# Cross-attention with two chained softmaxes: where the shifted scores stand on TensorE, and VectorE's order after it

## Chip, cores and metric

The kernel runs on all 8 cores of one Trainium2 chip. Each core takes 4 of the 32 batches; nothing is exchanged between cores. The metric is device time in microseconds of the slowest core, the median over runs. TensorE does the matmuls and transposes, VectorE, ScalarE and GpSimd the work between them, SyncE issues the DMAs. In the views they are PE (PEld for its weight loads), DVE, ACT, POOL and SP.

## What is computed

For each batch of 128 tokens with 320 features and 8 heads of 40:

```python
query = x @ Wq;  keyt = enc @ Wk;  valt = enc @ Wv          # enc: the first 124 context rows
hs     = mha(query, keyt, valt)                              # attention A
ca_q1  = einsum('btc,th->bch', ca, Wq_ca)[:, indices, :]     # ca: the last 4 context rows
ca_hs1 = mha(ca_q1, x, x)                                    # attention B
ca_hs2 = mha(ca_hs1 @ Wq, ca @ Wk_ca, ca @ Wv_ca)            # attention C, 4 keys
out    = (hs + ca_hs2) @ Wout + b_out + x
```

## The kernel before, in words

Every engine has its own instruction stream, written out by hand, and waits on semaphores. `B` is 4. On TensorE (lines 708 to 787) there is a start, then a loop over `b` = 0, 1, 2 (lines 723 to 760), then a last batch, `b` = 3, written out by itself (lines 763 to 787). VectorE has the same division: the loop is at lines 1192 to 1253, the last batch behind it. ScalarE's loop is at lines 921 to 953, GpSimd's at 447 to 455.

In one pass for batch `b`, TensorE makes the scores of attention B that are used for the maxima (`scores_B`, L570), the values of batch `b` (`project_values`, L464 to L467), applies the probabilities of attention A of batch `b-1` (`apply_probs_A`, L656, 2 times 20 matmuls), makes the scores of attention A (`scores_A`, L631, 16 matmuls of 64 rows), turns the maxima of B with an identity (`transpose_maxima`, L577), projects the queries of `b+1` (`project_queries`, L464 to L467, 8 matmuls of 352 columns in three chunks of 3, 3 and 2), makes the shifted scores of B (`shifted_scores_B`, L588, 8 matmuls), turns the output of A (`transpose_hs`, L669 to L672) and the probabilities of C (`transpose_probs_C`, L620) of `b-1`, turns the shifted scores of A of the first slot (`transpose_scores_A`, L640), applies the probabilities of B (`apply_probs_B`, L601), turns the queries of `b+1` (`transpose_queries`, L528), and goes on with the second slot of A, the output projection of `b-1` (L689 to L705) and the scores of C (L609).

VectorE stands in between at these places, each with a semaphore:

- `max_B` (L1044 on 512 columns) reads what `scores_B` left. `high_maxima` (L1056, a cast of 8 columns from SBUF to SBUF) and `low_maxima` (L1060, a subtraction with both inputs in SBUF) make `max_parts`, which `transpose_maxima` waits for (`max_split`).
- `fill_queries` (L1066) waits for `transpose_maxima` and writes `c_full`, which `shifted_scores_B` waits for (`c_filled`).
- `sums_A`, `normalise_A` (L1090, L1095) make `hs` of `b-1`, which `transpose_hs` waits for.
- `add_shares_C`, `max_C`, `shift_C` (L1121, L1126, L1130), then ScalarE's `exp_C` (L891), then `add_probs_C`, `invert_sums_C`, `normalise_C` (L1135, L1139, L1145) are one chain, each waiting for the one ahead. It ends in `p3n`, which `transpose_probs_C` waits for (line 614). `normalise_C` has both inputs, `p3` and `rec3`, in SBUF.
- `max_A` and `shift_A` (L1044 on 496 columns, L1077), once for each slot, wait for `scores_A`. `key_residue` and `low_key_part` (L1014, L1019) split the key part of the queries of `b+1` together with ScalarE.

ScalarE's order in one pass is: values of `b` (`v_hi`, `v_nat`), `exp_C` of `b-1`, `middle_values` (`v_mid`), `exp_B` twice (L847), `high_key_parts`, `round_hs`, `middle_key_parts`, `copy_q`, `place_key_parts` (which `transpose_queries` waits for), `copy_probs_C`, `exp_A` and the rest. GpSimd subtracts from SBUF to SBUF: `v_res` after `v_nat` (L420), `v_lo` after `v_mid` (L423), then `xb` (L430), and later `p_lo` and `x_l`.

Where `b` is 0 the pieces of `b-1` are missing on every engine, and TensorE has `last_rows(1, ...)`, `keys_behind_wq()` (L550) and `project_keys` besides. SyncE's DMAs are in a fixed order of their own; the change moves none of them.

The bodies that the change moves past each other on TensorE are:

```python
def transpose_maxima(b):
    pe.wait_ge(s.max_split, b + 1)
    wait(pe, s.weighted, b)
    mm(m.b_bank[:, 384:512], m.max_parts[...], m.ident_bf[:, :], ...).then_inc(s.maxT_made, 1)
def shifted_scores_B(b):
    pe.wait_ge(s.c_filled, b + 1)
```

Of the kernel before, what the change touches and what calls it, by code (L numbers as in the profile page):

```python
# [29 lines left out]
NX, NC = 3, 2  # L30
# [267 lines left out]
def xattn_kernel(nc, x, xT, cT, c_rows, caT, wq, wk, wv, wkca, wvca, wqT, wout, bias, const, out, vw_parts):  # L298
# [3 lines left out]
    with ctx:  # L302
        m = tensors(nc, ctx)
# [154 lines left out]
        def _(pe):  # L458
# [11 lines left out]
            def project_queries(b, chunks):  # L470

                if 0 in chunks:
                    pe.wait_ge(s.x_low, b + 1)
                    pe.wait_ge(s.x_split, b + 1)
                    wait(pe, s.v_copied, b)
                last = split_chain(m.r0[:, 0:H + HT], lambda k: m.x_h[:, b, k, :], lambda k: m.x_l[:, b, k, :],
                                   m.wq_h, m.wq_l, NX, chunks)
                if NX - 1 in chunks:
                    last.then_inc(s.qm_made, 1)
# [94 lines left out]
# [3 lines that stand above are left out]
                mm(m.b_bank[:, 384:512], m.max_parts[:, :, :].rearrange("p u d -> p (u d)"), m.ident_bf[:, :],  # L577
                   start=True, stop=True).then_inc(s.maxT_made, 1)

            def shifted_scores_B(b):  # L580

                pe.wait_ge(s.c_filled, b + 1)
                for u in range(2):
                    wait(pe, s.p_hi_made, 2 * (b - 1) + u + 1)
                    if b == 0:
                        pe.wait_ge(s.k_copied, u + 1)
                    for ch in range(PAIRS):
                        last = mm(m.t_bank[u][:, ch * S:(ch + 1) * S], m.m_st[slot_rows(u), b % 2, ch, :],  # L588
                                  m.c_full[slot_rows(u), :], start=True, stop=True)
                    last.then_inc(s.tB_made, 1)  # L590
# [31 lines left out]
            def scores_A(b, slots):  # L622

                pe.wait_ge(s.qT_copied, b + 1)
                pe.wait_ge(s.k_copied, 2 * (b // 2) + 2)
                at = (b % 2) * S
                for ch in range(PAIRS):
                    for u in slots:
                        if ch == 0:
                            pe.wait_ge(s.maxB_made, 2 * b + u + 1)  # L630
                        last = mm(m.s_bank[u][:, ch * SE:(ch + 1) * SE], m.qT[slot_rows(u), b % 2, ch, :],  # L631
                                  m.kT[slot_rows(u), b // 2, ch, at:at + SE], start=True, stop=True)
                        if ch == PAIRS - 1:
                            last.then_inc(s.sA_made, 1)
# [9 lines left out]
            def apply_probs_A(b, u):  # L644
                pe.wait_ge(s.p_split, 2 * b + u + 1)
                if u == 0:
                    pe.wait_ge(s.v_split, b + 1)
                    wait(pe, s.hs_made, b)
                    wait(pe, s.p3T_split, min(b, B - 2))
                    if b == 0:  # L650
                        pe.wait_ge(s.vw_split, 1)
                pairs = ((m.p_hi, m.v_hi), (m.p_hi, m.v_mid), (m.p_hi, m.v_lo), (m.p_lo, m.v_hi), (m.p_lo, m.v_mid))
                for ch in range(PAIRS):
                    h = 2 * ch + u
                    for n, (p, val) in enumerate(pairs):
                        last = mm(m.a_bank[:, h * (D + 1):(h + 1) * (D + 1)], p[0:SE, u, ch, :],  # L656
                                  val[0:SE, b % 2, h, :], start=(n == 0), stop=(n == len(pairs) - 1))
                last.then_inc(s.pvA_made, 1)
# [64 lines left out]
            for b in range(B - 1):  # L723
                scores_B(b)
                if b == 0:
                    last_rows(0, m.wkca, m.a_bank)
                project_values(b)
                if b > 0:
                    apply_probs_A(b - 1, 0)
                    apply_probs_A(b - 1, 1)  # L730
                scores_A(b, range(2))
                transpose_maxima(b)
                if b == 0:
                    last_rows(1, m.wvca, m.r1)
                    shifted_scores_B(b)
                    keys_behind_wq()
                project_queries(b + 1, range(0, 1))
                if b > 0:
                    shifted_scores_B(b)
                project_queries(b + 1, range(1, NX))  # L740
                if b > 0:
                    transpose_hs(b - 1)
                    transpose_probs_C(b - 1)
                transpose_scores_A(b, 0)
                if b == 0:
                    pe.wait_ge(s.kv2_masked, 2 * NX)
                    project_keys(1, 0, m.r1)
                apply_probs_B(b)
                transpose_queries(b + 1)
                transpose_scores_A(b, 1)  # L750
                if b == 0:
                    values_through_wout()
                else:
                    put_out_high(b - 1)
                    put_out_low(b - 1)
                    put_out_C(b - 1)
                scores_C(b)
                if b == 1:
                    pe.wait_ge(s.y_added, 1)
                    project_keys(1, 1, m.r1)  # L760


            b = B - 1
# [208 lines left out]
        def _(dve):  # L972
# [73 lines left out]
            def max_B(b, u):  # L1046
                find_max(m.s_bank[u][:, :].rearrange("p (c k) -> p c k", c=PAIRS), m.maxB[:, u, :],
                         s.sB_made, s.maxB_made, 2 * b + u + 1)
# [70 lines left out]
            def add_shares_C(b):  # L1119
                dve.wait_ge(s.weighted, b + 1)  # L1120
                v.tensor_reduce(m.s3[:, :], m.shares[:, :, :].rearrange("p h n -> p n h"), AX.X, ALU.add  # L1121
                                ).then_inc(s.s3_made, 1)
# [73 lines left out]
            for b in range(B - 1):  # L1196
                before = b > 0

                if before:
                    weigh_shares_C(b - 1)  # L1200
                max_B(b, 1)
                if before:
                    add_shares_C(b - 1)
                    max_C(b - 1)
                high_maxima(b)
                if before:
                    shift_C(b - 1)
                    sums_A(b - 1)
                low_maxima(b)
                if before:  # L1210
                    normalise_A(b - 1)
                    add_probs_C(b - 1)
                if b == 0:
                    mask_last_rows(0, m.a_bank, m.k2blk)
                if before:
                    fill_queries(b)
                max_A(b, 0)
                if before:
                    invert_sums_C(b - 1)
                else:  # L1220
                    fill_queries(b)
                shift_A(b, 0)
                if before:
                    normalise_C(b - 1)
                if before:
                    key_residue(b + 1)
                max_A(b, 1)
                if before:
                    low_key_part(b + 1)
                shift_A(b, 1)  # L1230
                if b == 0:
                    mask_last_rows(1, m.r1, m.v2blk)
                    dve.wait_ge(s.g_zeroed, 1)
                    v.tensor_copy(m.g[:, :, :, :, HT].rearrange("p b c j -> p (b c) j"),
                                  m.const[:, SUM_ROW:SUM_ROW + 2].unsqueeze(1).to_broadcast([128, B * PAIRS, 2])
                                  ).then_inc(s.g_placed, 1)
                    stack_queries(1)
                    low_v2()
                    key_residue(b + 1)
                    low_weights(m.wout, m.wout_h, m.wout_l, NX, s.wout_rounded, s.wout_split)  # L1240
                    low_key_part(b + 1)
                if before:
                    low_hs(b - 1)
                    low_probs_C(b - 1)
                stack_keys(b + 1)
                if before:
                    add_residual(b - 1)
                else:
                    dve.wait_ge(s.vw_rounded, 1)
                    v.tensor_tensor(m.vw_l[:, :], m.a_bank[:, 0:H], m.vw_h[:, :], ALU.subtract).then_inc(s.vw_split, 1)  # L1250
                sums_C(b)
                max_B(b + 1, 0)


            b = B - 1
# [117 lines left out]
```

## Time and profile before

| | |
|---|---|
| time, median of 3 runs | 76.65 us (76.49 to 77.18) |
| span of the slowest core in the profiled execution (core 7) | 74.6 us |
| spans of the 8 cores | 73.3 to 74.6 us |
| PE busy | 67.0 us, 90% |
| DVE, ACT, POOL busy | 51.0, 41.3, 26.6 us |

The span runs from the first to the last instruction of a core. The profiled execution's own time is this span with what lies around it: against the median that is 76.65 - 74.6 = 2.05 us. Times inside the profile count from the start of the span. PE's busy time counts matmuls with modelled ends that overlap each other, so for PE the starts are what is to be read: the time from one start to the next is what an instruction costs its queue.

### The profile page before, as it was taken

How to read it: one execution, taken by the hardware profiler on the slowest of the kernel's cores; microseconds unless marked ns; L12 is line 12 of the kernel's file. 1: busy time of each engine (PE TensorE's matmuls, PEld its weight loads, DVE VectorE, ACT ScalarE, POOL GpSimd, SP SyncE). 2: the span in 40 equal slices, each digit the busy share in tenths (PEclk: the TensorE clock that was granted, in tenths of full speed). 3: DMA queues.
4: the chain of work that ended last, by engine and by line, in shares of the span. 5: the costliest groups of instructions: out<-in, count | busy, mean ns of one | idle time of the engine just before them, and what ended most of it. 6: DMA issues, size and time to landing. Idle time of an engine off the chain costs nothing.

```text
span 74.6 us, 1743 instructions; the slowest of 8 cores (73.3 to 74.6 us)
## 1 busy us (share of the span) xinstructions
PE 67.0 (90%) x629; PEld 54.3 (73%) x629; DVE 51.0 (68%) x142; ACT 41.3 (55%) x98; POOL 26.6 (36%) x45
## 2 busy tenths in 40 slices
PE   4955846999999999999999999999999999998950
PEld 1303516998897899977977998987798998795730
DVE  3051559288499968318997951999883989979860
ACT  6332357735067809994457992636895438941400
POOL 5991000003229500188462089057047059200000
PEclk9999999999999999999999999999999999999998
DMA  0958999999992000004243002000000200000013
GB/s 3 249 89 194 319 233 234 336 360 301 251 352 101 4 0 0 0 0 174 55 113 110 0 0 97 0 0 0 0 0 9 88 4 0 0 9 0 0 43 133
DMA packets 4448, 7.20 MB, mean 97 GB/s; under 512 B 744, under 2 KB 2920, under 8 KB 4440
## 3 DMA queue, kind: packets, MB, share of 16 engines
q1 hardware_dynamic: 4440, 7.09, 33.1%
q8 instruction: 5, 0.08, 0.5%
q14 instruction: 3, 0.02, 0.1%
HBM read 6.11 MB, written 0.98 MB: 95 GB/s over the span
## 4 chain that ended last, share of the span: by engine, by line
PE 75%; DMA 10%; DVE 5%; SPq 3%; ACT 1%; issue 1%
DMA wk<-in_wk 10%; PE s_bank L631 7%; PE b_bank L550 6%; PE r L464 6%; PE b_bank L601 6%; PE t_bank L640 5%; PE a_bank L656 4%; PE b_bank L609 4%; PE r L465 4%; PE r L528 4%; PE r L467 2%; PE a_bank L561 2%; PE t_bank L588 2%; PE a_bank L540 2%; PE s_bank L570 2%; SPq L336 2%
## 5 line engine op out<-in xcount | busy, mean ns | idle before, releaser
L436 POOL TENSOR_TENSOR p_lo<-pA,p_hi 124x512 f16<-124x512 f32 x6 | 7.0, 1163 | 12.8 <-ACT p_hi L855 12.1
L1044 DVE TENSOR_REDUCE maxB<-s_bank 128x4 f32<-128x512 f32 x8 | 5.3, 686 | 2.0 <-PE s_bank L570 1.8
L410 POOL TENSOR_TENSOR x_l<-xT,x_h 128x256 fp32r<-128x256 f32 x3 | 2.2, 730 | 12.2 <-ACT x_h L792 12.0
L1044 DVE TENSOR_REDUCE maxA<-s_bank 128x4 f32<-128x496 f32 x8 | 5.3, 667 | 1.1 <-PE s_bank L631 1.0
L631 PE MATMUL s_bank<-kT,qT 64*128 64x124 f32 x64 | 5.7, 284 | 0.0
L1077 DVE TENSOR_TENSOR shift<-s_bank,maxA 128x496 f32<-128x496 f32 x8 | 5.4, 671 | 0.0
L847 ACT ACTIVATE pB<-t_bank 128x512 f32<-128x512 f32 x8 | 4.3, 593 | 1.6 <-PE t_bank L588 1.6
L1025 DVE SCALAR_TENSOR_TENSOR m_st<-r,const 128x512 bf16<-128x512 f32 x4 | 3.0, 752 | 3.0 <-PE r L528 3.0
L631 PEld LDWEIGHTS s_bank<-kT,qT 64*128 64x128 f32 x64 | 4.8, 187 | 0.3 <-issue 0.2
L852 ACT ACTIVATE pA<-t_bank 124x512 f32<-124x512 f32 x8 | 4.8, 597 | 0.3 <-PE t_bank L640 0.3
L420 POOL TENSOR_TENSOR v_res<-v_nat,v_hi 124x320 f32<-124x320 f32 x4 | 3.1, 771 | 5.1 <-ACT v_nat L792 5.0
L640 PE MATMUL t_bank<-ident,shift 128*124 128x128 f32 x32 | 4.9, 276 | 0.0
L855 ACT ACTIVATE p_hi<-t_bank 124x512 f16<-124x512 f32 x8 | 4.8, 600 | 0.0
L710 PE MATMUL s_bank<-warm 128*128 128x512 bf16 x8 | 3.6, 631 | 1.0 <-DVE warm L974 1.0
L601 PE MATMUL b_bank<-pB,x 128*64 128x128 f32 x64 | 4.4, 279 | 0.0
L656 PE MATMUL a_bank<-v_hi,p_hi 124*128 124x41 bf16 x32 | 4.4, 182 | 0.0
L656 PE MATMUL a_bank<-v_mid,p_lo 124*128 124x41 bf16 x32 | 4.3, 181 | 0.0
L656 PE MATMUL a_bank<-v_hi,p_lo 124*128 124x41 bf16 x32 | 4.3, 180 | 0.0
L656 PE MATMUL a_bank<-v_lo,p_hi 124*128 124x41 bf16 x32 | 4.3, 180 | 0.0
L656 PE MATMUL a_bank<-v_mid,p_hi 124*128 124x41 bf16 x32 | 4.3, 181 | 0.0
L423 POOL TENSOR_TENSOR v_lo<-v_res,v_mid 124x320 bf16<-124x320 f32 x4 | 3.3, 825 | 2.8 <-ACT v_mid L792 2.8
L550 PE MATMUL b_bank<-k2blk,wqT 128*128 128x128 f32 (+1 forms) x24 | 4.3, 308 | 0.0
(191 smaller groups left out, 217.1 us busy)
## 6 DMA issues: line engine op xcount, KB each, us to landing
x<-in_x SPq DMA_DIRECT2D x4, 256.0 KB, 10.5
xT<-in_xT SPq DMA_DIRECT2D x4, 192.0 KB, 9.0
wqT<-in_wqT SPq DMA_DIRECT2D x1, 768.0 KB, 9.3
out<-y SPq DMA_DIRECT2D x4, 160.0 KB, 1.8
wq<-in_wq SPq DMA_DIRECT2D x3, 176.0 KB, 5.3
cT<-in_cT SPq DMA_DIRECT2D x2, 256.0 KB, 8.8
wout<-in_wout SPq DMA_DIRECT2D x1, 480.0 KB, 10.2
vw<-vw_parts SPq DMA_DIRECT2D x3, 160.0 KB, 3.7
```

Source lines behind the costliest of these rows:

```text
L436: g.tensor_tensor(m.p_lo[0:SE, u, :, :], m.pA[0:SE, u, :, :], m.p_hi[0:SE, u, :, :], ALU.subtract).then_inc(s.p_split, 1)
L464: mm(dst, act_h(k), w_h[:, k, :], start=(k == 0), stop=False)
L550: last = mm(m.b_bank[:, ch * 128:(ch + 1) * 128], m.wqT[chunk_rows(j), j, ch * 128:(ch + 1) * 128], m.k2blk[chunk_rows(j), j, :], start=(j ...
L601: last = mm(m.b_bank[slot_rows(u), ch * S:(ch + 1) * S], m.x[:, b, 2 * ch + u, :], m.pB[:, u, ch, :], start=True, stop=True)
L631: last = mm(m.s_bank[u][:, ch * SE:(ch + 1) * SE], m.qT[slot_rows(u), b % 2, ch, :], m.kT[slot_rows(u), b // 2, ch, at:at + SE], start=Tru ...
L640: last = nc.tensor.transpose(m.t_bank[u][0:SE, ch * S:(ch + 1) * S], m.shift[:, u, ch, :], m.ident[:, :])
L656: last = mm(m.a_bank[:, h * (D + 1):(h + 1) * (D + 1)], p[0:SE, u, ch, :], val[0:SE, b % 2, h, :], start=(n == 0), stop=(n == len(pairs) - 1))
L847: nc.scalar.activation(m.pB[:, u, :, :], blocks(m.t_bank[u], S, PAIRS), ACT.Exp).then_inc(s.expB_made, 1)
L852: nc.scalar.activation(m.pA[0:SE, u, :, :], blocks(m.t_bank[u], SE, PAIRS), ACT.Exp).then_inc(s.expA_made, 1)
L855: nc.scalar.activation(m.p_hi[0:SE, u, :, :], blocks(m.t_bank[u], SE, PAIRS), ACT.Exp).then_inc(s.p_hi_made, 1)
L1044: v.tensor_reduce(dst, scores, AX.X, ALU.max).then_inc(sem, 1)
L1077: v.tensor_tensor(m.shift[:, u, :, :], scores_of_A(u), over(m.maxA[:, u, :], SE), ALU.subtract).then_inc(s.shifted, 1)
```

## The change

On TensorE, in the loop, `transpose_maxima(b)` moves ahead of `scores_A`, `shifted_scores_B(b)` stands directly behind `scores_A` for every `b`, and `project_queries(b + 1)` is one piece of eight matmuls. On VectorE, in the loop, the two operations on the maxima and `fill_queries` come first; the operations of attention C on batch `b-1` come behind them and between those of A. No operation is added or taken away. ScalarE, GpSimd, SyncE and the last batch are unchanged.

```diff
                 if b > 0:
                     apply_probs_A(b - 1, 0)
                     apply_probs_A(b - 1, 1)
+                transpose_maxima(b)
                 scores_A(b, range(2))
-                transpose_maxima(b)
+                shifted_scores_B(b)
                 if b == 0:
                     last_rows(1, m.wvca, m.r1)
-                    shifted_scores_B(b)
                     keys_behind_wq()
-                project_queries(b + 1, range(0, 1))
-                if b > 0:
-                    shifted_scores_B(b)
-                project_queries(b + 1, range(1, NX))
+                project_queries(b + 1, range(NX))
...
                 if before:
                     weigh_shares_C(b - 1)
                 max_B(b, 1)
+                high_maxima(b)
+                low_maxima(b)
                 if before:
+                    sums_A(b - 1)
+                fill_queries(b)
+                if before:
+                    normalise_A(b - 1)
                     add_shares_C(b - 1)
                     max_C(b - 1)
-                high_maxima(b)
+                else:
+                    mask_last_rows(0, m.a_bank, m.k2blk)
+                max_A(b, 0)
                 if before:
                     shift_C(b - 1)
-                    sums_A(b - 1)
-                low_maxima(b)
+                shift_A(b, 0)
                 if before:
-                    normalise_A(b - 1)
                     add_probs_C(b - 1)
-                if b == 0:
-                    mask_last_rows(0, m.a_bank, m.k2blk)
-                if before:
-                    fill_queries(b)
-                max_A(b, 0)
+                max_A(b, 1)
                 if before:
                     invert_sums_C(b - 1)
-                else:
-                    fill_queries(b)
-                shift_A(b, 0)
-                if before:
                     normalise_C(b - 1)
-                if before:
                     key_residue(b + 1)
-                max_A(b, 1)
+                shift_A(b, 1)
                 if before:
                     low_key_part(b + 1)
-                shift_A(b, 1)
```

## Rows read from the trace of the kernel before

**Rows 1.** The chain that ended last, shares of the span by engine.

```profile
PE 75%; DMA 10%; DVE 5%; SPq 3%; ACT 1%; issue 1%
```

**Rows 2.** The same chain in order of time (start, us, what): one projection matmul.

```profile
39.05 0.16 PE r L467
```

**Rows 3.** Timeline of PE, core 7, pass b = 1 (start, us, engine, line).

```profile
36.26 1.16 PE L631 MATMUL s_bank<-kT,qT 64*128 64x124 f32 x16
37.35 0.23 PE L577 MATMUL b_bank<-ident_bf,max_parts 128*128 128x128 bf16 x1
37.44 0.40 PE L464 MATMUL r<-wq_h,x_h 128*128 128x352 f32 x1
...
38.13 0.41 PE L588 MATMUL t_bank<-c_full,m_st 64*128 64x128 bf16 x8
...
39.38 0.38 PE L669 MATMUL r<-ident,hs 128*128 128x128 f32 x2
...
40.16 0.31 PE L620 MATMUL a_bank<-ident,p3n 128*96 128x128 f32 x1
...
41.87 0.66 PE L528 MATMUL r<-ident,q_nat 128*128 128x128 f32 x4
```

**Rows 4.** Timeline of DVE, core 7, pass b = 1.

```profile
35.36 0.68 DVE L1044 TENSOR_REDUCE maxB<-s_bank 128x4 f32<-128x512 f32 x1
35.96 0.58 DVE L1121 TENSOR_REDUCE s<-shares 128x32 f32<-128x256 f32 x1
...
36.67 0.37 DVE L1056 CAST max_parts<-maxB 128x8 bf16<-128x8 f32 x1
...
37.17 0.11 DVE L1060 TENSOR_TENSOR max_parts<-maxB,max_parts 128x8 bf16<-128x8 f32 x1
37.29 0.49 DVE L1095 TENSOR_TENSOR hs<-a_bank,recA 128x320 f32<-128x320 f32 x1
...
37.79 0.28 DVE L1066 TENSOR_TENSOR c_full<-b_bank,c_st 128x128 bf16<-128x128 f32 x1
37.98 0.67 DVE L1044 TENSOR_REDUCE maxA<-s_bank 128x4 f32<-128x496 f32 x1
38.56 0.20 DVE L1139 RECIPROCAL rec<-sum 128x8 f32<-128x8 f32 x1
38.69 0.67 DVE L1077 TENSOR_TENSOR shift<-s_bank,maxA 128x496 f32<-128x496 f32 x1
39.28 0.39 DVE L1145 TENSOR_TENSOR p3n<-p,rec 128x96 f32<-128x96 f32 x1
```

**Rows 5.** Timeline of DVE, core 7, last batch, where two of these stand elsewhere.

```profile
59.12 0.17 DVE L1056 CAST max_parts<-maxB 128x8 bf16<-128x8 f32 x1
...
64.29 0.26 DVE L1145 TENSOR_TENSOR p3n<-p,rec 128x96 f32<-128x96 f32 x1
```

**Rows 6.** Timeline of ACT, core 7, pass b = 1.

```profile
37.30 0.46 ACT L792 ACTIVATE v_mid<-v_res 124x320 bf16<-124x320 f32 x1
38.56 1.09 ACT L847 ACTIVATE pB<-t_bank 128x512 f32<-128x512 f32 x2 [0.80 <-PE t_bank L588]
...
41.16 0.36 ACT L792 ACTIVATE q_nat<-m_parts 128x192 f32<-128x192 bf16 x1
```

**Rows 7.** Timeline of POOL, core 7, pass b = 1.

```profile
36.25 0.76 POOL L420 TENSOR_TENSOR v_res<-v_nat,v_hi 124x320 f32<-124x320 f32 x1 [0.93 <-ACT v_nat L792]
...
38.68 0.87 POOL L430 TENSOR_TENSOR xb<-x,bias 128x320 f32<-128x320 f32 x1
```

**Rows 8.** Timelines of POOL and DVE, core 2, pass b = 0.

```profile
22.38 1.13 POOL L420 TENSOR_TENSOR v_res<-v_nat,v_hi 124x320 f32<-124x320 f32 x1
...
22.46 0.18 DVE L1234 COPY g<-const 128x32 f32<-128x32 f32 x1
```

**Rows 9.** The same two instructions on core 7.

```profile
23.54 0.79 POOL L420 TENSOR_TENSOR v_res<-v_nat,v_hi 124x320 f32<-124x320 f32 x1
...
23.71 0.66 DVE L1234 COPY g<-const 128x32 f32<-128x32 f32 x1
```

## Prediction

> **What bounds the kernel now.** Read first the chain that ended last: three quarters of it is TensorE [rows 1]. So look next at TensorE's timeline, at starts and not at busy time. From about 12 us to 64 us one PE instruction follows the other; what moves a PE start in a loop pass moves the end by as much, unless a later wait swallows it. The third view is VectorE's timeline beside it, for the two places where PE takes something from VectorE in the changed stretch: `c_full` ahead of L588, and `p3n` ahead of L620. Of the first the reader sees a small real wait: `c_full` ends at 37.79 + 0.28 = 38.07 [rows 4], L588 starts at 38.13 [rows 3]. Of the second he sees cover: `p3n` ends at 39.28 + 0.39 = 39.67, L620 starts at 40.16, 0.49 later [rows 3, 4]. The change rearranges who is early at these two. The pattern stands twice, in the passes b = 1 and b = 2; b = 1 is worked out.
>
> **What lies around the span.** The sums are made against the profiled execution, whose span of 74.6 us with the 2.05 us around it stands at the median of 76.65. I add the differences to 76.65.
>
> **Part 1: the maxima come first, and PE waits for them.** VectorE's `max_B` ends at 35.36 + 0.68 = 36.04 [rows 4]. In the new order the cast follows at 36.08 for 0.17, as in the last batch where it also stands directly behind [rows 5], and `low_maxima` at 36.28 for 0.11 (its row of b = 1) to 0.17 (as long as the cast) [rows 4, 5]. I take the longer: 36.45. From the end of a VectorE result to PE's start are 0.06 (38.07 to 38.13, above), so `transpose_maxima` starts at 36.50. PE could have taken it at about 36.2, since L631 started at 36.26 [rows 3]. The new wait is 0.3 us; behind it in PE's queue stands everything.
>
> **Part 2: what PE saves.** Behind the transpose the next matmul starts 0.09 to 0.10 later (37.35 to 37.44), so `scores_A` starts at 36.60 in place of 36.26. It takes 1.09 to the next start (36.26 to 37.35): 37.69. From the start of L588 to that of L669 were 1.25 (38.13 to 39.38), with five projection matmuls in it; now there are eight, three more at 0.16 [rows 2]: 37.69 + 1.25 + 0.48 = 39.42 in place of 39.38 [rows 3]. So the gains (no wait for `c_full`, one change fewer between kinds of matmul) give back 0.30 of the 0.34 that were lost. L588 itself has nothing to wait for: `c_full` starts after the transpose (36.50 + 0.23 + 0.04 = 36.77) and is ready at 37.05, 0.6 early. From L669 to L620 are 0.78 (39.38 to 40.16): PE arrives at L620 at 40.20, 0.04 later than before.
>
> **Part 3: `p3n` is late.** This is what decides. VectorE works in order. From the start of `c_full` to the end of `p3n` it had 39.67 - 37.79 = 1.88 us, because the sum of the shares, the maximum, the shift and the normalising of `hs` were already done while it waited for TensorE, and the second `max_A` came behind. In the new order all of these stand between, and the second `max_A` too. By start to start [rows 4]: `fill_queries` 0.19 (37.79 to 37.98); `normalise_A` and `add_probs_C` 0.50 (37.29 to 37.79); `add_shares_C` and `max_C` 0.71 (35.96 to 36.67); the first `max_A` with a small operation behind it, until its result can be used, 0.71 (37.98 to 38.69; `shift_C` takes the place that the reciprocal had); `shift_A` 0.59 (38.69 to 39.28); the second `max_A` 0.58 (37.98 to 38.56); the reciprocal 0.20 and 0.04 until its result is used; `p3n` 0.26 where nothing holds it [rows 5]. Sum 3.78: `p3n` is ready at 36.77 + 3.78 = 40.55, L620 starts at 40.61. PE arrives at 40.20: a new wait of 0.41. `scores_A` doesn't hold VectorE: its first half is there at 37.7 to 37.8, and `max_A` is reached at 36.77 + 0.19 + 0.41 + 0.71 = 38.08. ScalarE's `exp_C` (0.2) lies beside `shift_A` (0.59).
>
> L620 moves from 40.16 to 40.61: **0.45 us for each of two passes**, 0.90 together. Bounds: 0.37 with the short `low_maxima` and small overlaps, 0.60 if `p3n` takes the 0.39 that it took in b = 1 [rows 4].
>
> **Part 4: what follows later costs nothing, and why.** `exp_C` waits for `shift_C`, which ends at about 38.85 and no longer at 37.1, and ScalarE holds `v_mid` and both `exp_B` behind it. `v_mid` starts at 39.0, not 37.30; the two `exp_B` at 39.4, not 38.56, to 40.5 [rows 6]. ScalarE had 0.80 idle there, so its later work moves by 0.4 to 0.8 only. The next that PE needs of it is `q_nat` from L792: it ended at 41.52 [rows 6] and L528 starts at 41.87 [rows 3]. It now ends at 41.9 to 42.0 (behind `low_key_part`, which itself stands behind the second `shift_A`), while L528 comes at 41.87 + 0.45 = 42.32. The cover is 0.3 to 0.4; were it gone, each 0.1 would cost 0.2 in all. `hs` is ready at 37.5 for an L669 at 39.42. The output projection needs `o_l` from VectorE about 43.2 and has it at 42.3.
>
> In the pass b = 0 nothing of batch b-1 exists; `max_parts` is ready before PE comes to it, and `k2blk`, now made behind `fill_queries`, is ready 1.5 us before `keys_behind_wq`. I take 0, between -0.1 and +0.1. The last batch is unchanged and starts from the same distances. No DMA moves. Sum: 76.65 + 0.90 = 77.55, forecast 77.6.
>
> **Rivals.** (a) *GpSimd holds `low_maxima`.* In b = 1 the cast of the maxima took 0.37 and ended at 37.04, just behind GpSimd's `v_res` (36.25 + 0.76 = 37.01), against 0.17 with GpSimd idle [rows 4, 5, 7]; `p3n` took 0.39 and ended 0.12 behind `xb` (39.55), against 0.26 [rows 4, 5, 7]. So these wait for a GpSimd operation that is under way. `low_maxima` would start at 36.28 and `v_res` at 36.25: if `v_res` holds it, it ends at 37.05, 0.6 later, PE idles for 0.9, and all behind shifts: 1.05 for each pass, 76.65 + 2.1 = 78.75. Against it: on core 2 the copy of `g` started 0.08 behind `v_res`, took only 0.18, and it was `v_res` that was long (1.13) [rows 8]; on core 7, 0.17 behind, the copy was held (0.66) [rows 9]. At a distance of 0.03 VectorE should get through.
> The Trainium skill (SBUF — State Buffer, on the engines' ports) says that a VectorE instruction with two SBUF inputs and a GpSimd instruction that reads SBUF exclude each other for the whole instruction and that whoever issues first wins. By that rule, taken with the starts as recorded, this rival would be the forecast, at its 78.75. Core 2's rows show a win for the one with the later recorded start.
>
> (b) *`p3n` is held by `xb`.* `xb` comes 1.38 behind `v_mid` (37.30 to 38.68) [rows 6, 7], so at 40.4, and `p3n` starts at 40.29, 0.1 ahead. If `xb` were first, `p3n` would end 0.12 behind it, at 41.4, and L620 start 0.85 later still: 1.30 for each pass, 79.25. It decides only if `xb` starts over 0.1 earlier than `p3n`.
>
> (c) *Not slower: `p3n` is in time.* If VectorE's row of operations between `c_full` and `p3n` takes under 3.37 and not 3.78, L620 finds its input, and each pass ends 0.04 late: 76.7. If the maxima were also ready at 36.2, PE would gain the 0.3 of the first wait as well: 0.26 gained a pass, 76.1. For it speaks that PE's work is the bound and gets shorter by the wait for `c_full`. Against it, all the prices are of the same operations on the same sizes, and VectorE has no idle time in between that could shrink. This is also what comes out if the wait moved to a place that I have not found cover for in the profile.
>
> **How the numbers follow.** Forecast 0.64, (a) 0.12, (b) 0.06, (c) 0.18. The forecast's own range is 77.3 to 77.9 (2 times 0.37 to 0.60, with 0.1 for b = 0). The range is to leave out no more than 2 in 10: 76.8 cuts the better half of (c), 78.8 holds (a) and leaves out (b). Over or under by 1% (0.77 us) is about what a measurement of this kernel can tell from no change; slower by that means over 77.42. The forecast lies just above: seven in ten of its 0.64, with all of (a) and (b), give slower 0.62; the rest of it and most of (c) give same 0.34; faster 0.04.
>
> **What the profile of the changed kernel would show.** Right: a wait of 0.2 to 0.35 ahead of L577 for `max_parts` in b = 1 and 2; L588 directly behind L631 without a wait; 1.7 from L588 to L669; a wait of 0.3 to 0.5 ahead of L620 for `p3n`, and none ahead of L528; the distance from L631's old place to L620 grown by 0.45; `v_res` long, not `low_maxima`. Wrong: `low_maxima` of 0.7 (rival a); `p3n` of 0.8 or more behind `xb` (b); no wait at L620 (c); or a wait at L528 or L601 for ScalarE, which would mean that the later `exp_C` was priced too low.

## The result and the profile after

| | before | after |
|---|---|---|
| median | 76.64 us (4 runs, 76.49 to 77.18) | 80.12 us (4 runs: 78.05, 78.46, 81.79, 81.91) |
| ratio | | 1.0183, interval 1.0105 to 1.0262 |
| one pass, L570 to the next L570, b = 1 and b = 2 | 12.31, 11.07 us | 13.34, 12.11 us |

The change makes the kernel slower. In two of its four runs two cores took some 2 to 5 us longer than the others and set the time; the ratio leaves these two runs out, and by it the time is 1.0183 times 76.64 = 78.04 us (77.44 to 78.65). The forecast was 77.6. The loop passes b = 1 and b = 2 grew by 1.03 and 1.04 us, 2.07 in all; the longer time of single cores lies elsewhere (experiment 5). The forecast had 0.90.

The spans of the profiled run show both effects (span, mean granted TensorE clock):

```profile
core 3: 74.6 us, clock 1.000
...
core 6: 80.0 us, clock 0.887
core 7: 76.0 us, clock 0.955
```

The sums below are read on core 7, which has only the first effect. The chain that ended last was taken from core 6:

```profile
PE 61%; DVE 17%; DMA 9%; issue 5%; SPq 3%; ACT 1%
```

Against [rows 1] VectorE's share grew from 5% to 17% (18% in the same chain on core 7): in places PE no longer follows itself but waits for VectorE. PE's timeline of core 7, b = 1, in the place of [rows 3]:

```profile
36.48 0.23 PE L577 MATMUL b_bank<-ident_bf,max_parts 128*128 128x128 bf16 x1 [0.77 <-DVE max_parts L1057]
36.64 1.16 PE L631 MATMUL s_bank<-kT,qT 64*128 64x124 f32 x16
37.63 0.40 PE L588 MATMUL t_bank<-c_full,m_st 64*128 64x128 bf16 x8
...
39.35 0.38 PE L669 MATMUL r<-ident,hs 128*128 128x128 f32 x2
...
40.58 0.31 PE L620 MATMUL a_bank<-ident,p3n 128*96 128x128 f32 x1 [0.37 <-DVE p3n L1142]
```

There are two waits: 0.77 for the maxima, where 0.3 was forecast, and 0.37 for `p3n`, where 0.41 was. L588 has none, and from it to L669 are 1.72 (forecast 1.73). VectorE's timeline of the same stretch, in the place of [rows 4], says why the first wait is so long:

```profile
34.74 0.68 DVE L1041 TENSOR_REDUCE maxB<-s_bank 128x4 f32<-128x512 f32 x1
35.45 0.17 DVE L1053 CAST max_parts<-maxB 128x8 bf16<-128x8 f32 x1
35.66 0.77 DVE L1057 TENSOR_TENSOR max_parts<-maxB,max_parts 128x8 bf16<-128x8 f32 x1
...
36.74 0.29 DVE L1063 TENSOR_TENSOR c_full<-b_bank,c_st 128x128 bf16<-128x128 f32 x1 [0.20 <-PE b_bank L577]
...
40.26 0.26 DVE L1142 TENSOR_TENSOR p3n<-p,rec 128x96 f32<-128x96 f32 x1
```

and GpSimd's, in the place of [rows 7]:

```profile
35.63 0.77 POOL L420 TENSOR_TENSOR v_res<-v_nat,v_hi 124x320 f32<-124x320 f32 x1 [0.92 <-ACT v_nat L789]
...
40.39 0.87 POOL L430 TENSOR_TENSOR xb<-x,bias 128x320 f32<-128x320 f32 x1
```

`low_maxima` works on 8 columns and took 0.77, from 35.66 to 36.43. `v_res` took its usual 0.77 and ended at 36.40. That is rival (a) as it was described, at the distance of 0.03 that it was described with.

### The profile page after: what moved, and what is told of

It reads as the page before. It is cut to its first block, busy times and chain, and to the rows that moved or that the text cites. A ratio compares the mean times of both kernels' runs of the same rounds, so it can differ in the third digit from the quotient of the medians.

```text
span 80.0 us, 1743 instructions; the slowest of 8 cores (74.6 to 80.0 us)
## 1 busy us (share of the span) xinstructions
PE 69.3 (87%) x629; PEld 57.0 (71%) x629; DVE 51.7 (65%) x142; ACT 41.0 (51%) x98; POOL 26.5 (33%) x45
## 4 chain that ended last, share of the span: by engine, by line
PE 61%; DVE 17%; DMA 9%; issue 5%; SPq 3%; ACT 1%
DMA wk<-in_wk 9%; PE b_bank L550 8%; PE b_bank L601 5%; PE t_bank L640 5%; PE s_bank L631 4%; PE b_bank L609 3%; PE r L528 3%; PE r L464 3%; DVE s L1118 2%; PE s_bank L570 2%; DVE max_parts L1057 2%; PE a_bank L561 2%; PE r L465 2%; DVE hs L1092 2%; PE a_bank L540 2%
## 5 line engine op out<-in xcount | busy, mean ns | idle before, releaser
L550 PE MATMUL b_bank<-k2blk,wqT 128*128 128x128 f32 (+1 forms) x24 | 6.1, 398 | 0.0
L888 ACT ACTIVATE p<-sh 128x32 f32<-128x32 f32 x4 | 0.9, 230 | 9.0 <-DVE sh L1127 9.0
L550 PEld LDWEIGHTS b_bank<-k2blk,wqT 128*128 128x128 f32 (+1 forms) x24 | 4.5, 254 | 1.3 <-issue 0.9
L601 PE MATMUL b_bank<-pB,x 128*64 128x128 f32 x64 | 4.4, 279 | 0.0
```

The source lines that it names most:

```text
L550: last = mm(m.b_bank[:, ch * 128:(ch + 1) * 128], m.wqT[chunk_rows(j), j, ch * 128:(ch + 1) * 128], m.k2blk[chunk_rows(j), j, :], start=(j ...
L601: last = mm(m.b_bank[slot_rows(u), ch * S:(ch + 1) * S], m.x[:, b, 2 * ch + u, :], m.pB[:, u, ch, :], start=True, stop=True)
```

## The experiments

The passes of each are from L570 to L570, the same on every core within a few hundredths; those of one core are given. "+" is the time from the start of L570. Before: L577 +3.36, L588 +4.14, L620 +6.17. After: L577 +3.10, L588 +4.25, L620 +7.20. "After" in a diff is the changed kernel.

**1. The meeting taken away.** `v_res` starts behind `low_maxima`.

```diff
 # after, split_values
                 pool.wait_ge(s.v_copied, b + 1)
+                pool.wait_ge(s.max_split, b + 1)
```

> The changed kernel, with GpSimd's v_res also waiting for max_split, so that it cannot run beside low_maxima. Theory L (v_res, which starts 0.03 ahead, holds low_maxima: it took 0.77 in the changed kernel): low_maxima takes 0.11 to 0.17, transpose_maxima starts 2.5 behind the first scores_B matmul and not 3.10, and each of the passes b = 1 and 2 is 0.6 shorter (13.34 to about 12.75); in all 1.2 us less than the changed kernel, about 77.0. Rival theory S (low_maxima is long for a reason of its own, the wait for the cast or its 8 columns of bf16): it still takes 0.7 and more, the passes stay at 13.3. The wait ahead of L620 stays at about 0.4 under both.

78.15 us (77.18 to 79.69), ratio 1.013 (1.0072 to 1.0187). The passes are 12.75 and 11.51, where the forecast's own terms give 12.31 + 0.45 = 12.76. VectorE and PE, core 7:

```profile
35.96 0.17 DVE L1058 TENSOR_TENSOR max_parts<-maxB,max_parts 128x8 bf16<-128x8 f32 x1
39.98 0.26 DVE L1143 TENSOR_TENSOR p3n<-p,rec 128x96 f32<-128x96 f32 x1
```

```profile
36.19 0.23 PE L578 MATMUL b_bank<-ident_bf,max_parts 128*128 128x128 bf16 x1 [0.18 <-DVE max_parts L1058]
...
40.29 0.31 PE L621 MATMUL a_bank<-ident,p3n 128*96 128x128 f32 x1 [0.36 <-DVE p3n L1143]
```

`low_maxima` takes 0.17, L578 comes at +2.51, and everything behind it is 0.59 earlier (L621 +6.61). So 0.59 of the 1.03 a pass is the meeting with `v_res`, and the wait for `p3n` is a second loss, untouched. The time was expected at about 77.0 and did not get there: by its ratio it is 1.013 times 76.54 = 77.54.

**2. The wait for `p3n` filled.** `transpose_probs_C` goes behind the four transposes that used to follow it.

```diff
 # after, TensorE's loop
                     transpose_hs(b - 1)
-                    transpose_probs_C(b - 1)
                 transpose_scores_A(b, 0)
...
+                if b > 0:
+                    transpose_probs_C(b - 1)
                 apply_probs_B(b)
```

> The changed kernel, with transpose_probs_C moved on TensorE behind transpose_scores_A of the first slot (0.53 of work). Theory P (p3n, late by the length of VectorE's row of operations, is the second wait): the wait of 0.39 disappears and nothing else comes late, each pass 0.4 shorter (13.34 to about 12.95), in all 0.8 us less, about 77.5. Rival theory Q (ScalarE, late by exp_C, would have stopped PE right behind, at apply_probs_B or transpose_queries): the wait shows up there instead and the passes stay above 13.2.

80.53 us (77.9 to 80.77). Three of its four runs had a core some 3 us longer than the rest, so there is no ratio, and the passes decide: 13.04 and 11.82. That is 0.30 and 0.29 less than after, between the two theories (12.95, and over 13.2), and not the whole wait. Part of it comes back ahead of L528 (core 0, PE and ACT):

```profile
41.37 1.09 PE L601 MATMUL b_bank<-pB,x 128*64 128x128 f32 x16
42.55 0.63 PE L528 MATMUL r<-ident,q_nat 128*128 128x128 f32 x4
```

```profile
42.04 0.36 ACT L790 ACTIVATE q_nat<-m_parts 128x192 f32<-128x192 bf16 x1
```

From L601 to L528 are 1.18, against 1.03 of before (41.87 in [rows 3], with L601 at 40.84): ScalarE's `q_nat`, at 42.40, is now what comes last.

**3. Both.** The two edits together.

> Both edits. If the two waits are independent links of one chain on TensorE, the savings add: 1.0 for each pass (13.34 to 12.35), the level of the kernel before, 76.6 to 76.8. If they share time (VectorE's late c_full is what makes p3n late), the sum is 0.6 to 0.8 for each pass, 77.0 and more.

77.01 us (76.3 to 79.63, 10 runs), ratio 1.0024 (0.9989 to 1.0059). Passes 12.45 and 11.22: 0.89 less than after, which is 0.59 + 0.30. The two losses are independent and add. 1.0 was expected; the difference is again ahead of L528 (1.17 from L601 on core 0, against 1.03 of before), so each pass stays 0.14 or 0.15 above before.

**4. The meeting avoided in VectorE's order.** The operation on the shares goes between the two on the maxima.

```diff
 # after, VectorE's loop
-                if before:
-                    weigh_shares_C(b - 1)
                 max_B(b, 1)
                 high_maxima(b)
+                if before:
+                    weigh_shares_C(b - 1)
                 low_maxima(b)
```

> The changed kernel with weigh_shares_C moved from ahead of the second max_B to between high_maxima and low_maxima, as the last batch has it. All of max_B, cast and low_maxima come earlier; low_maxima should start 0.05 to 0.1 ahead of v_res and not 0.03 behind it. Theory L with 'who starts first holds the other': low_maxima takes 0.16, transpose_maxima starts 2.4 behind scores_B, each pass 0.65 shorter (about 12.7), 76.9 in all. If GpSimd takes the lock ahead of its recorded start, low_maxima is still held (0.7) and the passes stay at 13.3.

The passes are 12.61 and 11.38, another 0.14 under those of the first experiment, since L577 comes at +2.39. The distance turned round (core 0, DVE and POOL):

```profile
36.09 0.15 DVE L1057 TENSOR_TENSOR max_parts<-maxB,max_parts 128x8 bf16<-128x8 f32 x1
```

```profile
36.19 0.77 POOL L420 TENSOR_TENSOR v_res<-v_nat,v_hi 124x320 f32<-124x320 f32 x1 [0.93 <-ACT v_nat L789]
```

With VectorE 0.10 ahead neither is longer than alone. The median is 79.72 us (76.52 to 80.2, 11 runs), since eight of the eleven had a core some 3 us longer. The ratio of the other three is 1.002 (0.9978 to 1.0062), less than the 0.61 us that the two passes are above before would give (1.008); with three runs this stays open, and the passes are what is read here.

**5. The first pass as before.** The extra 3 us lie in b = 0, where TensorE's order changed too.

```diff
 # after, TensorE's loop: for b = 0 the order of before
-                transpose_maxima(b)
-                scores_A(b, range(2))
-                shifted_scores_B(b)
                 if b == 0:
+                    scores_A(b, range(2))
+                    transpose_maxima(b)
                     last_rows(1, m.wvca, m.r1)
+                    shifted_scores_B(b)
+                else:
+                    transpose_maxima(b)
+                    scores_A(b, range(2))
+                    shifted_scores_B(b)
+                if b == 0:
                     keys_behind_wq()
```

> The changed kernel, with TensorE's order of the kernel before in the pass b = 0 alone (shifted_scores_B between last_rows and keys_behind_wq again, transpose_maxima behind scores_A). The passes b = 1 and 2 don't change: 13.34 and 12.11, and the time stays 1.9 to 2.1 above the kernel before. In the changed kernel the granted clock of two cores fell from 1.00 to 0.50 at about 24 us, during keys_behind_wq, which stood directly behind the twelve small matmuls of last_rows; in the kernel before it fell on none. Theory K (the order of TensorE's work in this pass decides): no core shows it here, in any execution. Rival theory R (it comes by chance, whatever the order): cores show it as often as with the changed kernel, in some half of the executions, 3.3 us longer.

78.43 us (77.94 to 78.9, 6 runs), ratio 1.0219 (1.0165 to 1.0273). Passes 13.34 and 12.11, as after, and none of the six runs had such a core. What happens in one is in the stretches of core 6 of the changed kernel (stretch, length, busy time and instructions of PE, PEld, DVE, ACT, POOL, then the granted clock, DMA share and GB/s):

```profile
22.00:24.00 2.00, 2.00 (x16) 1.70 (x15) 1.97 (x6) 0.26 (x1) 1.06 (x2) 1.00 0.14 47
24.00:26.00 2.00, 2.00 (x9) 1.44 (x8) 1.90 (x7) 1.75 (x5) 0.69 (x1) 0.58 0.02 4
26.00:28.00 2.00, 2.00 (x7) 1.55 (x8) 1.19 (x3) 0.19 (x1) 0.24 (x1) 0.50 0.00 0
```

and in its group of 24 matmuls of `keys_behind_wq`:

```profile
22.42 6.07 PE L550 MATMUL b_bank<-k2blk,wqT 128*128 128x128 f32 x24
```

The clock fell from 2.4 to 1.2 GHz while TensorE, by its busy time, was busy throughout (2.00 of 2.00 in every such stretch from 12 us on), and these matmuls took 6.07 instead of the 4.30 of before on the same core. From L570 to L570 the pass b = 0 took 20.50 there and 17.25 on core 0, which kept its clock.

**6. The two halves of the change by themselves.** TensorE's new order with VectorE's old one, and the reverse. Their diffs are the two halves of the change's own diff.

> TensorE's new order with VectorE's order of before. low_maxima is then ready at 3.3 behind scores_B (37.28 in the kernel before), so transpose_maxima, now ahead of scores_A, waits 1.1: starts at +3.35. Then all behind it is shifted: each pass about 0.9 longer than before (12.31 to 13.2), total about 78.4. If TensorE's new order by itself were the gain and VectorE's order the loss, the pass would be under 12.31.

> VectorE's new order with TensorE's order of before. transpose_maxima stands behind scores_A at +3.36; low_maxima may be held by v_res without harm (ready at +3.1). fill_queries runs at once, c_full is ready 0.1 to 0.2 earlier and the wait ahead of shifted_scores_B goes (-0.12), but the row of 3.78 to p3n starts at +3.63: L620 at +7.47 in place of +6.17, each pass 1.2 to 1.3 longer (13.5), total about 79.1. Rival: if p3n had cover left, the pass would be 12.2.

TensorE's half: 84.38 us (83.91 and 84.84), ratio 1.101. The pass b = 1 took 13.15, where 13.2 was expected, but the time is 6 us above the expected 78.4. All eight cores had the lower clock in b = 0, whose pass took about 23 us (17.30 before), in the profiled run; that is most of the 6 us. Here a wait stands ahead of it (core 0):

```profile
21.70 0.41 PE L588 MATMUL t_bank<-c_full,m_st 64*128 64x128 bf16 x8 [0.96 <-DVE c_full L1063]
...
23.37 7.07 PE L550 MATMUL b_bank<-k2blk,wqT 128*128 128x128 f32 x24
```

VectorE's half: 79.23 us (78.98 and 79.48), ratio 1.0339 (1.026 to 1.0418), passes 13.60 and 12.38. L620 comes at +7.46 and its wait is 1.29:

```profile
40.63 0.31 PE L620 MATMUL a_bank<-ident,p3n 128*96 128x128 f32 x1 [1.29 <-DVE p3n L1145]
```

`low_maxima` is held here too (0.76, 0.03 behind `v_res`), but costs nothing, since PE takes the maxima later. So VectorE's half alone costs more a pass than both halves (1.29 against 1.03), and TensorE's costs less in these two passes (0.84) but far more in b = 0. Against both halves with the meeting taken away (0.44, experiment 1) either is worse: the orders belong together, and neither half by itself would have been a gain.

**7. All repairs, and a third meeting.** Experiments 2, 4 and 5, and ScalarE makes `exp_C` behind both `exp_B`, so that nothing that PE waits for stands behind `exp_C`.

```diff
 # after with the edits of 2, 4 and 5; ScalarE's loop
-                if b > 0:
-                    exp_C(b - 1)
-                else:
+                if b == 0:
                     round_v2()
                 middle_values(b)
-                if b == 0:
-                    exp_B(0, 0)
-                    exp_B(0, 1)
+                exp_B(b, 0)
+                exp_B(b, 1)
                 if b > 0:
-                    exp_B(b, 0)
-                    exp_B(b, 1)
+                    exp_C(b - 1)
```

> The changed kernel with the repairs together: weigh_shares_C between high_maxima and low_maxima; transpose_probs_C behind transpose_scores_A of the first slot; ScalarE's exp_C behind both exp_B and not ahead of middle_values; the pass b = 0 of TensorE as before. By the chain: pass b = 1 was 12.61 with the first repair; the wait ahead of L620 (0.39) goes, and the one of 0.15 that came up ahead of transpose_queries in the run with both edits goes with the earlier ScalarE: 12.1 to 12.2, against 12.31 of the kernel before. In all 0.2 to 0.4 less than the kernel before, 76.2 to 76.4: ratio 0.995 to 0.998. If ScalarE's exp_C, now later, holds add_probs_C and with it p3n, the pass is 12.4 or more and the time equal or above.

A miss: 77.51 us (77.17 to 78.22), ratio 1.0123 (1.0071 to 1.0176), passes 12.80 and 11.55. The reason is in two rows of core 0 (DVE, POOL):

```profile
38.19 0.83 DVE L1129 TENSOR_TENSOR sh<-s,max 128x32 f32<-128x32 f32 x1
```

```profile
38.09 0.88 POOL L430 TENSOR_TENSOR xb<-x,bias 128x320 f32<-128x320 f32 x1
```

An earlier `v_mid` on ScalarE brings GpSimd's `v_lo` and `xb` forward by 1.8 us against experiment 4 (`xb` from +6.29 to +4.46), and `xb` now stands across `shift_C`, 0.10 ahead of it. `p3n` is late by 0.40 again.

**8. `xb` moved away, and ScalarE's order kept.** The first makes `xb` right behind GpSimd's part of `p_lo`; the second is experiments 2, 4 and 5 without the edit of ScalarE.

```diff
 # kernel of 7, GpSimd's loop
                     split_probs_A(b, 1)
+                    add_bias(b)
...
-                add_bias(b)
+                else:
+                    add_bias(b)
```

> The kernel of the run with all repairs, whose shift_C took 0.83 in place of 0.18, ending just behind GpSimd's xb (38.09 to 38.97), now with xb made right behind the second p_lo, where VectorE has nothing with two SBUF inputs. Theory L (exclusion between VectorE operations with two SBUF inputs and GpSimd operations that read SBUF): shift_C takes 0.18, p3n comes 0.6 earlier, the pass b = 1 goes from 12.80 to 12.2, under the 12.31 of the kernel before; in all 0.2 less than the kernel before, ratio 0.995 to 0.999. Rival: shift_C was long for its own reason (it waits for ScalarE or for max_C): still 0.8, pass 12.8, ratio 1.012.

> The same repairs as in the run with all of them, but ScalarE's order left as it was (exp_C ahead of v_mid), so that v_mid, v_lo and xb come late again and shift_C meets no GpSimd operation. The pass b = 1 is then 12.61 less the wait ahead of L620 and plus what comes up ahead of transpose_queries: 12.3 to 12.35, level with the kernel before (12.31); ratio 0.998 to 1.003. If it were 12.2 or less, ScalarE's order was never in the way.

The first misses too: 77.44 us, ratio 1.0104 (1.005 to 1.0158). In the loop `shift_C` is back at 0.18 and the pass b = 2 is 10.94, but b = 1 is 12.92. There the earlier `xb` pushed `x_h` and `v_res` back, onto the maxima (core 0, DVE, then POOL):

```profile
34.60 0.43 DVE L1057 CAST max_parts<-maxB 128x8 bf16<-128x8 f32 x1
...
35.28 0.62 DVE L1061 TENSOR_TENSOR max_parts<-maxB,max_parts 128x8 bf16<-128x8 f32 x1
```

```profile
34.55 0.45 POOL L414 TENSOR_TENSOR x_h<-xT,x_h 64x128 fp32r<-64x128 f32 x1
35.11 0.76 POOL L420 TENSOR_TENSOR v_res<-v_nat,v_hi 124x320 f32<-124x320 f32 x1
```

The last batch is longer as well: from L570 to the last matmul are 14.50 where before had 14.17, since `xb` holds `shift_C` there (0.70).

The second: 76.80 us (76.31 to 77.08, 12 runs), ratio 1.0018 (0.9987 to 1.0049), passes 12.32 and 11.09. In b = 1 and 2 none of these operations is held. It is as fast as the kernel before, as expected, and no faster: from L601 to L528 it has 1.18 (39.87 to 41.05, core 0), again for `q_nat`.

**9. Better than before?** Two tries: the kernel before with `fill_queries` ahead of `add_probs_C`, which should end the small wait for `c_full`, and the kernel of 7 with `xb` of b = 0 ahead of GpSimd's loop and those of b = 1 and 2 where the last try put them.

```diff
 # the kernel before, VectorE's loop
-                    add_probs_C(b - 1)
...
                 if before:
                     fill_queries(b)
+                    add_probs_C(b - 1)
```

> The kernel before with one swap on VectorE: fill_queries ahead of add_probs_C. c_full is ready 0.09 earlier; the wait of 0.12 ahead of L588, the only one that TensorE had there, shrinks to 0.03 and nothing else moves: pass 12.22 in place of 12.31, 0.18 in all, ratio 0.997 to 0.999, too little to be told by the time, visible in the pass. If the pass stays at 12.31, the 0.12 was not a wait for c_full but the change between kinds of matmul.

```diff
 # kernel of 7, GpSimd
             split_values(0)
+            add_bias(0)
             for b in range(B):
...
                     split_probs_A(b, 1)
+                    if b > 0:
+                        add_bias(b)
...
-                add_bias(b)
+                else:
+                    add_bias(b)
```

> The kernel of the run with xb out of the way, whose second pass fell to 10.94 (kernel before 11.07) while its first rose to 12.91: there xb, now between p_lo and x_l, pushed x_h and v_res so that x_h held the cast (0.43) and v_res held low_maxima (0.62). Here the xb of batch 0 is made ahead of the loop, where GpSimd is idle from 26 to 31 us, and the others as in that run. Theory L: cast 0.17, low_maxima 0.16, shift_C 0.18 in both passes, 12.17 and 10.94: 0.27 less than the kernel before, ratio 0.995 to 0.999. If the first pass stays above 12.3, something else than GpSimd's reads holds VectorE there.

The first: 76.46 us (12 runs), ratio 0.9986 (0.9949 to 1.0023); passes 12.27 and 11.04, 0.04 and 0.03 less than before, where 0.09 was expected. In b = 1 `c_full` is now ready 0.13 ahead of L588 (core 0), so no more than 0.03 or 0.04 of what stands ahead of L588 was a wait for it. The time is not told apart from no change. The second: passes 12.19 and 10.95, as expected, 0.24 less than before in all, and yet 77.15 us against 77.04 of the kernel before, run beside it, ratio 1.0004 (0.9972 to 1.0036): the 0.995 to 0.999 that was expected did not come. The gain was given back in the last batch (core 0, DVE and POOL):

```profile
61.44 0.69 DVE L1133 TENSOR_TENSOR sh<-s,max 128x32 f32<-128x32 f32 x1
```

```profile
61.22 0.87 POOL L430 TENSOR_TENSOR xb<-x,bias 128x320 f32<-128x320 f32 x1
```

`xb` of the last batch now holds `shift_C` there, the second `shift_A` behind it is late, and PE goes from L605 to L644 in 1.28 (62.20 to 63.48) where before had 1.02; the whole last batch is 0.32 longer, as in the first of experiment 8. No version that was run is shown to beat the kernel before.

## Why the prediction was right in direction and too low in the loop

- **The chain of reasoning.** PE's starts set the end, and the pass repeats: right. What L620 comes later or earlier than before shows in the pass b = 1 to 0.01 (after, experiments 1, 4 and both halves).
- **Part 1, the step that failed.** "`low_maxima` at 36.28 for 0.11 to 0.17" had the wrong size: it took 0.77, and PE's new wait was 0.77 and not 0.3; without the meeting it takes 0.17 and each pass is 0.59 shorter (experiment 1). The step behind it was the choice, in rival (a), that "at a distance of 0.03 VectorE should get through". It rested on one pair of rows of core 2 [rows 8], against the pair of core 7 [rows 9]. With GpSimd ahead by 0.03 (here and in VectorE's half alone), 0.05, 0.10, 0.17 and 0.22 (experiments 7 to 9) VectorE was held every time. In all traces together `low_maxima` overlapped a GpSimd operation 272 times: in the 87 where GpSimd started first, by 0.01 to 0.19, it was held until that ended, and in the 185 where it started first itself, by 0.01 to 0.11, it took 0.15 to 0.17. The Trainium skill (SBUF — State Buffer, section "SBUF: two separate sides") has the rule that of such a pair whoever starts first has the shared ports for the whole instruction and the other is blocked. These rows agree, and the copy of [rows 8] does not; 78.75, the time by that rule, has a growth of 2.1, where the two passes grew by 2.07.
- **The price of rival (a)** was 1.05 a pass, measured 1.03 and 1.04. Its mechanism, place and size were all on paper, and so was its sign in the profile, a `low_maxima` of 0.7; only the chance of 0.12 was wrong.
- **Part 2** was right: L588 without a wait, 1.15 from L577 to it against 1.19, 1.72 on to L669 against 1.73.
- **Part 3** was right: from `c_full`'s start to the end of `p3n` are 3.78 (36.74 to 40.52), the sum of 3.78 to the hundredth, and no term of it was off by more than 0.02; the wait was 0.36 to 0.37 against 0.41. With the meeting removed, the pass is the forecast's (experiment 1). Rival (b) did not happen: `p3n` started 0.13 ahead of `xb` (0.11 by the prediction's times) and took 0.26.
- **Part 4** was right for b = 1 and 2: no wait at L528. For b = 0 "between -0.1 and +0.1" nearly holds where the clock stays (17.25 on core 0 and 17.42 on core 7, against 17.30), but the step missed that TensorE's new order in b = 0 can bring the clock down, 3.2 us on the core that it happens to. By the cores' spans, of 35 runs with that order (after and experiments 1 to 4 and TensorE's half) 19 had a core some 3 us longer; of 56 runs with the old order in b = 0 (the other experiments) none had. Nor had any of the 19 runs of the kernel before that were made beside experiments 1 to 4 on the same chip. The order of the operations in b = 0 is shown as the cause; which of them does it is not.
- **The measured time**, 78.04, lies nearer the forecast than the loop does: the passes alone would give 78.7, just above the interval of 77.44 to 78.65, which rests on two runs. Experiment 5, with the same passes b = 1 and 2 and six runs, has 1.0219. That 78.04 is only 0.4 from 77.6 is luck and bears out no part of the sum. The forecast's own range of 77.3 to 77.9 was too narrow; the wide range held because it took in (a).

## What to carry to other kernels

A small VectorE operation between SBUF buffers that PE waits for is priced by the GpSimd operation that it may meet (0.77 here, not 0.17), unless it is sure to start first: 0.03 on the wrong side cost all of it. An order that moves it, or GpSimd's work, has to be looked through for the next meeting, in the last batch too: three of the kernels here (experiment 7, the first of 8, the second of 9) only exchanged one meeting for another. Where an order on VectorE changes, sum all operations that now stand between one result that TensorE needs and the next: that sum was right to 0.01. A stretch in which the change is priced at nothing has to be read for its granted clock as well, over several runs and cores.

## What the runs showed of the hardware that was not expected

- A GpSimd operation that is 0.03 us ahead is enough: `v_res` 35.63, `low_maxima` 35.66, held to 36.43. With VectorE 0.10 ahead (36.09 against 36.19) neither pays. The exception is the copy of `g`: 0.08 behind it took 0.18 [rows 8], and so it did 0.04 and 0.06 behind (core 5 of before and of experiment 3), with a `v_res` of 1.10 and 1.12; at 0.16 and 0.17 it was held (0.67 and 0.66). There both operations stand directly behind another of their engine, but this is not what decides, since the same is so in b = 0 of TensorE's half alone (core 0, DVE, then POOL), and there `low_maxima` was held. What lets the copy through is open.

```profile
18.89 0.47 DVE L1057 TENSOR_TENSOR max_parts<-maxB,max_parts 128x8 bf16<-128x8 f32 x1
```

```profile
18.88 0.46 POOL L414 TENSOR_TENSOR x_h<-xT,x_h 64x128 fp32r<-64x128 f32 x1
```

- Casts with a single SBUF input are held as well (0.43 instead of 0.17 behind `x_h`, and 0.37 behind `v_res` in [rows 4]), not only operations with two.
- The granted clock fell from 1.00 to 0.50 on a TensorE that was busy in the whole 2 us stretch before (2.00 of 2.00, 16 matmul instructions). The same holds for the other cores with the longer pass in the traces of after and of experiments 2 and 4. In TensorE's half alone, with a wait of 0.96 ahead, it fell on all cores.
